# Token mixing of two FFNs moved from VectorE and GpSimd into TensorE's sums

### What is the reference?

```python
h = _layernorm(x) * (1 + cb) + sb
x_prev = jnp.concatenate([zeros, h[:, :-1, :]], axis=1)
xr = mu_r * h + (1.0 - mu_r) * x_prev
xk = mu_k * h + (1.0 - mu_k) * x_prev
r = sigmoid(einsum('btc,dc->btd', xr, W_r))
k = einsum('btc,dc->btd', xk, W_k)
x = x + gb * (r * einsum('btc,dc->btd', square(relu(k)), W_v))
```

### What was edited?

w_now = mu * W and w_before = W - w_now are made once, on GpSimd. The receptance and key products are each made of two matmuls that add up in the bank: h with w_now, and h shifted by one token with w_before. The differences and the mixed copies go, and with them their semaphores. The gate of the FFN waits for the sum of the batch before, since its output tile is no longer written earlier. The counts of dummy matmuls ahead of the receptance products go from 20 to 7 (first batch) and from 28 to 7 (last).

```diff
-BUSY_FIRST = {..., T_R0: 20, ...}
-BUSY_LAST = {..., T_R1: 28, ...}
+BUSY_FIRST = {..., T_R0: 7, ...}
+BUSY_LAST = {..., T_R1: 7, ...}
...
+            def mix_weights():
+
+                pool.wait_ge(s["late_loaded"], 16 * N_LATE)
+                for n in range(2):
+                    for j in range(2):
+                        nc.gpsimd.tensor_scalar(w_now[:, n, j], ffn_w[:, n, j], ffn_mu[:, n, j:j + 1], None,
+                                                ALU.mult).then_inc(s["mix_step"], 1)
+                pool.wait_ge(s["mix_step"], 4)
+                nc.gpsimd.tensor_tensor(w_before[:, :, :, :], ffn_w[:, :, 0:2], w_now[:, :, :, :], ALU.subtract)\
+                    .then_inc(s["mix_step"], 1)
...
-                elif T == T_DIFF0 and not first:
-                    diff(0, b)
...
-                elif T == T_DIFF1 and not last:
-                    diff(1, b)
...
             def ffn_r(n, b, dst):
-                pe.wait_ge(s[f"mix{n}_done"], 2 * b + 1)
-                by_tile(dst, mix_r[n], ffn_w[:, n, 0], f"r{n}_ps")
+                if isinstance(b, int) and b == 0:
+                    pe.wait_ge(s["mix_step"], 5)
+                pe.wait_ge(s[f"hc{2 * n}_done"], b + 1)
+                h = h_ch[2 * n]
+                for t in range(NT):
+                    out = dst[:, P * t:P * (t + 1)]
+                    pe.matmul(out, h[:, 1 + P * t:1 + P * (t + 1)], w_now[:, n, 0], start=True, stop=False)
+                    mm = pe.matmul(out, h[:, P * t:P * (t + 1)], w_before[:, n, 0], start=False, stop=True)
+                mm.then_inc(s[f"r{n}_ps"], 1)
 
             def ffn_k(n, b, dst):
                 pe.wait_ge(s[f"r{n}_done"], b + 1)
-                pe.wait_ge(s[f"mix{n}_done"], 2 * (b + 1))
-                pe.matmul(dst[:, :], ffn_w[:, n, 1], mix_k[n], start=True, stop=True).then_inc(s[f"k{n}_ps"], 1)
+                pe.matmul(dst[:, :], w_now[:, n, 1], h_ch[2 * n][:, 1:], start=True, stop=False)
+                pe.matmul(dst[:, :], w_before[:, n, 1], h_ch[2 * n][:, 0:L],
+                          start=False, stop=True).then_inc(s[f"k{n}_ps"], 1)
...
-            def mix(n, b, dst, j):
-
-                dve.wait_ge(s[f"diff{n}_done"], b + 1)
-                nc.vector.scalar_tensor_tensor(dst[n], h_diff[n], ffn_mu[:, n, j:j + 1], h_ch[2 * n][:, 0:L],
-                                               ALU.mult, ALU.add).then_inc(s[f"mix{n}_done"], 1)
...
             def ffn_gate(n, b, src):
 
+                dve.wait_ge(s[("x2_done", "x4_done")[n]], b)
                 dve.wait_ge(s[f"r{n}_done"], b + 1)
```

More of the change, by code:

```diff
@@ L71 @@
 T_HC0 = 61
-T_DIFF0 = 62
-T_MIX0 = 64
 T_R0 = 66
@@ L108 @@
 T_HC2 = 189
-T_DIFF1 = 190
-T_MIX1 = 192
 T_R1 = 194
@@ L115 @@
 assert T_OUT < PERIOD * DEPTH
-BUSY_FIRST = {T_UZG: 4, T_X1: 30, T_HC0: 28, T_R0: 20, T_K0: 5, T_KV0: 8, T_HC1: 34, T_Q: 6, T_K: 5, T_ROW: 40}
-BUSY_LAST = {T_OC: 7, T_X3: 5, T_HC2: 36, T_R1: 28, T_K1: 5, T_KV1: 10}
+BUSY_FIRST = {T_UZG: 4, T_X1: 30, T_HC0: 28, T_R0: 7, T_K0: 5, T_KV0: 8, T_HC1: 34, T_Q: 6, T_K: 5, T_ROW: 40}
+BUSY_LAST = {T_OC: 7, T_X3: 5, T_HC2: 36, T_R1: 7, T_K1: 5, T_KV1: 10}
 def build(nc, x, w_in, w_norm, b_in, w_x, b_x, w_dt, b_dt, w_out, b_out, f0, c0T, wmod0,
@@ L165, in build @@
         ffn_mu = sb("ffn_mu", [P, 2, 2])
+        w_now = sb("w_now", [P, 2, 2, D])
+        w_before = sb("w_before", [P, 2, 2, D])
         mod = sb("mod", [P, 2, 5, D])
@@ L202, in build @@
         h_ch = [sb(f"h_ch{n}", [P, 1 + L]) for n in range(3)]
-        h_diff = [x_hat[1][:, :, :].rearrange("p t c -> p (t c)"), x_hat[3][:, :, :].rearrange("p t c -> p (t c)")]
-        mix_k = h_diff
         ffn_out = [sb(f"ffn_out{n}", [P, NT, D]) for n in range(2)]
-        mix_r = [t[:, :, :].rearrange("p t c -> p (t c)") for t in ffn_out]
         r_tanh = [sb(f"r_tanh{n}", [P, L]) for n in range(2)]
@@ L237, in build @@
         modrow_ps modcol_ps mod_ready gate_step modrow_done mod_stored w_scaled bias_exp
-        w_turn_ps w_turn_done w_fold_ps neg_filled ones_loaded
+        w_turn_ps w_turn_done mix_step w_fold_ps neg_filled ones_loaded
         mod_loaded gb1_loaded x_loaded
@@ L244, in build @@
         scan_step y_done out_ps x1_done
-        hc0_ps hc0_done diff0_done mix0_done r0_ps r0_done k0_ps k0_done ksq0_done kv0_ps kv0_done x2_done
+        hc0_ps hc0_done r0_ps r0_done k0_ps k0_done ksq0_done kv0_ps kv0_done x2_done
         hc1_ps hc1_done q_ps q_full k_ps k_full v_ps v_done
@@ L251, in build @@
         oc_ps oc_done wo_ps x3_done
-        hc2_ps hc2_done diff1_done mix1_done r1_ps r1_done k1_ps k1_done ksq1_done kv1_ps kv1_done
+        hc2_ps hc2_done r1_ps r1_done k1_ps k1_done ksq1_done kv1_ps kv1_done
         x4_done out_stored waited""".split()
@@ L473, in inv_std @@
                                         ALU.pow).then_inc(s[f"ln{n}_rs"], 1)
[L475 to L480, removed]
             def rest(n, b):
@@ L541, in stage @@
                     if isinstance(b, int) and b == 1:
-                        pool.wait_ge(s["mix0_done"], 2)
+                        pool.wait_ge(s["hc0_done"], 1)
                     pool.wait_ge(s["ln0_hat"], NT * (b + 1))
@@ L567, in stage @@
                                             ALU.add).then_inc(s["xh_done"], 1)
+                    if first:
+                        mix_weights()
                 elif T == T_GATE0:
@@ L1118, in ffn_gate @@
                     .then_inc(s[f"kv{n}_done"], 1)
[L1120 to L1124, removed]
             def stage(b, q, T):
@@ L1177, in stage @@
                     rms_sum(b)
[L1178 to L1181, removed]
                 elif T == T_SCAN:
@@ L1203, in stage @@
                         .then_inc(s["x1_done"], 1)
[L1204 to L1207, removed]
                 elif T == T_KV0 + 1:
@@ L1215, in stage @@
                         .then_inc(s["x3_done"], 1)
[L1216 to L1219, removed]
                 elif T == T_KV1 + 1:
```

### Where does the old version spend its time?

How to read it: one execution, slowest core, us unless ns; L and a number is a source line. 1 busy time by engine, 2 the same in 40 slices (tenths; PEclk the granted TensorE clock), 3 DMA queues, 4 the chain that set the end, 5 groups by cost and what they waited for, 6 DMA issues and landing times.

```text
span 551.2 us, 15181 instructions
## 1 busy us (share of the span) xinstructions
PE 457.8 (83%) x6070; PEld 265.2 (48%) x6070; DVE 385.4 (70%) x1061; ACT 286.5 (52%) x523; POOL 233.0 (42%) x366
## 2 busy tenths in 40 slices
PE   7677566878889888898989897989897986889886
PEld 3465343345345544454445544544554553444464
DVE  5664448697788987889687759995888675764222
ACT  1022501756573658456844666567647763564521
POOL 3314635635551666166715573567245403211110
PEclk9799877879886989599968797989689998978799
DMA  5200470271128004700471025401540171000000
GB/s 135 76 20 1 112 113 2 93 115 43 27 89 116 27 2 132 114 29 4 130 108 36 3 74 118 82 4 56 115 62 3 56 146 32 22 9 2 2 25 20
DMA packets 40772, 32.45 MB, mean 59 GB/s; under 512 B 7157, under 2 KB 39414, under 8 KB 40702
## 3 DMA queue, kind: packets, MB, share of 16 engines
q1 hardware_dynamic: 36782, 29.18, 24.8%
q10 hardware_dynamic: 3920, 2.31, 2.1%
HBM read 19.43 MB, written 11.56 MB: 56 GB/s over the span
## 4 chain that ended last, share of the span: by engine, by line
PE 43%; DVE 23%; issue 12%; POOL 11%; ACT 4%; DMA 3%; SPq 3%; POOLq 0%; DVEq 0%; ACTq 0%
PE pv_bank L864 9%; DVE row_max L1139 8%; PE col_bank L840 5%; PE row_bank L822 5%; PE end L767 4%; PE front L767 4%; POOL rstd L472 3%; SPq L339 2%; PE end L876 2%; DMA q_stack<-max_rows 2%; PE front L948 2%; PE front L761 2%; DVE stats L991 2%; DVE x_hat L1006 2%; PE row_bank L805 2%
## 5 line engine op out<-in xcount | busy, mean ns | idle before, releaser
L1139 DVE TENSOR_REDUCE row_max<-row_bank 128x1 f32<-128x384 f32 (+3 forms) x448 | 183.7, 452 | 81.5 <-PE row_bank L805 80.5
L678 ACT ACTIVATE probs<-col_bank 128x512 f32<-128x512 f32 x288 | 167.0, 593 | 114.5 <-PE col_bank L805 113.2
L822 PE MATMUL row_bank<-k_stack,q_stack 48*64 48x512 bf16 (+7 forms) x1024 | 125.3, 325 | 26.6 <-DVE row_max L1139 24.4
L840 PE MATMUL col_bank<-q_stack,k_stack 51*64 51x512 bf16 (+7 forms) x1024 | 125.6, 325 | 14.4 <-DMA q_stack<-max_rows 7.2
L864 PE MATMUL pv_bank<-probs,v_aug 128*32 128x256 f32 (+3 forms) x1536 | 99.1, 357 | 0.0
L822 PEld LDWEIGHTS row_bank<-k_stack,q_stack 48*64 48x64 bf16 x1024 | 41.0, 111 | 110.9 <-DVE row_max L1139 68.5
L805 PE MATMUL row_bank<-mask_row,identb 64*64 64x128 bf16 (+1 forms) x576 | 67.5, 231 | 0.0
L805 PE MATMUL col_bank<-mask_col,identb 64*64 64x128 bf16 (+1 forms) x576 | 67.2, 230 | 0.0
L840 PEld LDWEIGHTS col_bank<-q_stack,k_stack 51*64 51x64 bf16 x1024 | 41.1, 112 | 35.0 <-ACT probs L678 14.4
L864 PEld LDWEIGHTS pv_bank<-probs,v_aug 128*32 128x32 f32 x1536 | 33.4, 112 | 25.8 <-issue 8.5
L472 POOL TENSOR_TENSOR rstd<-var_eps,neg_half 128x4 f32<-128x4 f32 x32 | 35.9, 1122 | 17.4 <-DVE var_eps L1000 15.1
(11 more groups left out here) (161 smaller groups left out, 762.3 us busy)
## 6 DMA issues: line engine op xcount, KB each, us to landing
k_stack<-k_parts SPq DMA_DIRECT2D x14, 384.0 KB, 8.2
q_parts<-qk_part SPq DMA_DIRECT2D x8, 384.0 KB, 2.9
q_stack<-q_parts SPq DMA_DIRECT2D x16, 192.0 KB
k_parts<-qk_part SPq DMA_DIRECT2D x7, 384.0 KB, 2.6
mod<-mod_rows SPq DMA_DIRECT2D x8, 320.0 KB, 3.3
x_in<-in_L_attn_x SPq DMA_DIRECT2D x8, 256.0 KB, 2.8
q_stack<-q_parts SPq DMA_DIRECT2D x16, 128.0 KB
q_stack<-max_rows SPq DMA_DIRECT2D x128, 3.0 KB
```

What stands on the lines that cost most here:

```text
L678: nc.scalar.activation(probs[:, g % 2, k], col_bank[(g + k) % 2][:, :], ACT.Exp)\
L822: pe.matmul(dst[row:row + HP, c0:c0 + size], q_stack[row:row + HALF, q, t, HP * i:HP * (i + 1)], k_stack[row:row + HALF, q, t, 0:size], st ...
L840: pe.matmul(dst[HP - row:2 * HP - row, c0:c0 + size], k_stack[row:row + KB, q, t, HP * i:HP * (i + 1)], q_stack[row:row + KB, q, t, HP * i:L],
L1139: op = nc.vector.tensor_reduce(dst[:, pair, i:i + 1], src[:, c0:c0 + HP * (i + 1)], AX_X, ALU.max)
```

### How fast was the old version?

| | us |
|---|---|
| kernel before, median of 3 | 551.44 |
| the profiled execution | 553.03 |
| its span | 551.2 |
| TensorE matmul busy | 457.8 (83%) |
| VectorE busy | 385.4 (70%) |
| ScalarE busy | 286.5 (52%) |
| GpSimd busy | 233.0 (42%) |
| GpSimd, 14 differences (L479), 1.035 each | 14.5 |
| mean granted TensorE clock | 0.876 |

### Did it help?

New time over old: 1.0227, so slower.

The changed kernel takes 560.94 us (median of 6 runs, 559.30 to 564.46); the kernel before took 548.00 us beside it (median of 6). The ratio is 1.0227, with a 95% interval of 1.0188 to 1.0265: 12.4 us slower, slower beyond its interval, and just about at the 2% line. The ratios leave out executions more than 1.5% above the fastest of their kernel and are not exactly quotients of the medians; where a ratio is given in us, it is that share of 548.00. The profiled execution took 560.31 us and its span is 558.5 us.

What follows compares the result with a forecast made beforehand. TensorE (49.1 us busy) and VectorE (46.2) were taken to have only a few us to spare in a 56 us period. The sum was 551.4 + 9 (overlapped periods) - 5 (overlap) + 1 (ends) = 556 us, range 544 to 568.

Steps and rivals of the forecast that it cites:

- the start of the sum: Time of the kernel before, 551.4 us, to which the forecast added its terms.
- The products: On TensorE, one more matmul per receptance and key product: 42.6 us added, 5.3 per batch, 2.7 per FFN.
- the overlap: Where TensorE waits anyway, part of the added matmul time was claimed to cost nothing: 5 us taken off.
- the relief: Mixes gone from VectorE (3.3 us per batch) and differences from GpSimd (about 0.7), claimed to come back: 4.0 per batch.
- seven periods: Overlapped stretch, all eight batches taken as in flight: 5.3 - 4.0 = 1.3 us lost per period, 9 us in all.
- the freed VectorE time: In TensorE's row-score loads, waiting nearly 8 us per batch for VectorE's maxima, 3.3 us per batch was to come back.
- The ends: In the serial chain, a difference and a mix (about 1.7 us) leave, two products (about 2.3) enter: +1 in all.
- the dummy matmuls: At the two ends, 34 filling matmuls go, out of time when TensorE had little else to do; no size given.
- The full periods: In overlapped periods, added TensorE work was nearly offset by freed time: 1.3 us lost each, before 5 us off in all.

Runs made afterwards that it cites:

- second trace: The kernel before, unchanged, traced again because the first trace's execution was some 5 us longer than the median of its runs; 548.38 us, span 546.6 us.

### Why was the prediction right or wrong?

The forecast was 556 us, a little slower, with a range of 544 to 568 us; 560.94 us lies in it and the direction is right. The size of the change is not: 4.6 us of slowdown were forecast and 12.4 measured, and the start of the sum, 551.44 us, lay 3.4 us above the 548.00 us of the later median, which hid a part of the miss. The sum had two large terms that were both too large. The products, with the overlap taken off, stood at 34.4 us and cost 28.1; the relief stood at 29.7 us and gave 15.6. That these errors went against each other, and so the time came out in the range, is luck.

**The main cause of the slowdown** is the second matmul that each receptance and each key product now has on TensorE. With these second matmuls left out, and all else as in the changed kernel, it took 535.75 us, 0.9715 of the kernel before; with them, 1.0227. They cost 28.1 us, while the rest of the change, the work taken off VectorE and GpSimd above all, gives back 15.6 us. The difference is the 12.4 us measured.

**The price of the products was oversized.** The forecast doubled the busy time of the old groups, 42.6 us or 2.7 per FFN, and charged seven periods with 5.3 us each, 37 us. A group made twice as long in one go does not take twice as long. These are an FFN's two products in the second trace of the kernel before, at the full clock (start us, length us):

```profile
81.26 1.16 PE L767 MATMUL front<-ffn_w,ffn_out 128*128 128x128 f32 x8
...
83.59 1.13 PE L876 MATMUL front<-x_hat,ffn_w 128*128 128x512 f32 x2
```

and in the kernel after, from the first to the last matmul of each product:

```profile
83.17 0.49 PE L873 MATMUL front<-w_now,h_ch 128*128 128x128 f32 x2
...
84.84 0.39 PE L874 MATMUL front<-w_before,h_ch 128*128 128x128 f32 x2
...
85.91 1.12 PE L879 MATMUL front<-h_ch,w_now 128*128 128x512 f32 x2
86.87 1.02 PE L880 MATMUL front<-h_ch,w_before 128*128 128x512 f32 x2
```

The receptance product grows from 1.16 to 2.06 us (83.17 to 85.23), the key product from 1.13 to 1.98 us (85.91 to 87.89): 1.75 us per FFN, 28.0 us for 16. At full clock the old groups would have held 16 x 2.29 = 36.6 us, so 8.6 us of the 42.6 were charged for joining a run that is already there, and 6.0 for half clock. The half clock shows in a key product of the second trace before, and in the granted clock of that stretch (0.50, the lower of the two levels, 1.2 GHz):

```profile
255.24 2.07 PE L876 MATMUL end<-x_hat,ffn_w 128*128 128x512 f32 x2
```

```profile
255.00:258.00 3.00, 2.99 (x24) 1.08 (x18) 1.20 (x3) 1.81 (x5) 0.71 (x1) 0.50 0.00 0
```

Four of the eight key products of the second FFN ran so, wholly or in most part, in either trace before, and none after. That the sum of 28.0 equals the 28.1 us measured is partly chance. With the second matmuls left out only in the eight FFNs that run where the pipeline fills and drains, the kernel took 543.47 us; with them left out only in the eight of the full periods, 550.74 us. By the ratios they cost 2.2 us per FFN at the ends and 1.4 in the full periods. The Trainium skill, "TensorE: Matmul & The Clock Gate", section "Single matmul latency", splits the latency of a bf16 matmul into a fixed part and a part by columns; these matmuls are float32, and a fixed part paid once for a longer run would be in line with 1.16 + 1.16 becoming 2.06.

**The step that failed is that the freed VectorE time would come back in TensorE's waits for the row maxima.** The forecast took 3.3 + 0.7 us per batch as regained, 28 us, and 1.7 us at the ends beside it. Alone, with the second matmuls left out, the relief measured 15.6 us. With two matmuls for each product it was worth about 6 us, give or take 5: the kernel before with its products made twice took 570.21 us (1.0341), the changed kernel 1.0227. The wait for the maxima did not take it up. Over the whole run TensorE's weight loads of the row scores stood idle for 109.5 us in the second trace before, 108.6 after, and 110.1 with the second matmuls left out; its matmuls waited for the maxima for 24.5, 25.4 and 24.3 us.

What shrank were short waits of other kinds, and the half clock. These are the second FFN's receptance product and the turning of the split maxima, in the second trace before, and then with the second matmuls left out:

```profile
L767 PE MATMUL end<-ffn_w,ffn_out 128*128 128x128 f32 x64 | 11.0, 324 | 4.8 <-DVE ffn_out L1109 4.8
L903 PE MATMUL turn<-identb,max_wide 128*128 128x128 bf16 x32 | 7.7, 241 | 3.2 <-POOL max_wide L512 3.2
```

```profile
L873 PE MATMUL end<-w_now,h_ch 128*128 128x128 f32 x64 | 9.3, 288 | 0.1
L906 PE MATMUL turn<-identb,max_wide 128*128 128x128 bf16 x32 | 7.9, 246 | 0.4 <-POOL max_wide L500 0.4
```

TensorE's wait for the mixed copy fell by 4.7 us and that for GpSimd by 2.8; the receptance and key products, the same number of matmuls of the same size, were busy for 36.5 us in place of 41.8, now all at full clock; the wait ahead of the second FFN's key products rose by 1.1 (1.0 to 2.1). Together that is 11.7 of the 12.6 us between the spans of these two traces. It is a reading and not a test of each item: with the products made twice beside the mixed copies, the wait for GpSimd was down to 0.4 us and most products ran at full clock too, though the 4.8 us wait for the mixed copy was still there. So what set the clock in these slots stays open. A wait that adds up to a lot over a period need not take up a saved microsecond: here the moved work had its waits in other slots.

**The ends were not even.** The forecast counted one difference and one mixed copy against two products there, +1 us, and took the rest as seven overlapped periods with all eight batches in flight. Five are in flight at most, and only four periods are full. The changed kernel is 7.4 us behind by the addition that makes x1 in batch 3 (x1 is the output of the first mixer, made once per batch; 177.10 us for 169.74 in the second trace before). TensorE's share of that is the second matmuls: with them left out everywhere, or only at the ends, this addition comes 6.7 us sooner (170.39 and 170.40). The relief's share is nothing: without the second matmuls it still does not come sooner than in the kernel before. One possible reason is seen in the trace. Before, GpSimd's difference waited for h_ch and held back the addition to x_bo behind it. With the difference gone, that addition starts while VectorE normalizes. This is VectorE in the kernel after, then GpSimd, from the timeline:

```profile
72.69 2.48 DVE L1011 TENSOR_SCALAR x_hat<-x,mean_var,rstd 128x128 f32<-128x128 f32 x4 [1.48 <-POOL rstd L467]
```

```profile
72.63 0.46 POOL L595 TENSOR_TENSOR g_bo<-bo_sb,mod 128x128 f32<-128x128 f32 x1
73.16 1.26 POOL L599 TENSOR_TENSOR x_bo<-x,g_bo 128x512 f32<-128x512 f32 x1
```

And the two in the second trace of the kernel before:

```profile
72.41 1.11 DVE L1006 TENSOR_SCALAR x_hat<-x,mean_var,rstd 128x128 f32<-128x128 f32 x4 [1.48 <-POOL rstd L472]
```

```profile
75.66 1.04 POOL L479 TENSOR_TENSOR x_hat<-h_ch 128x512 f32<-128x512 f32 x1 [3.28 <-ACT h_ch L647]
...
77.18 1.59 POOL L600 TENSOR_TENSOR x_bo<-x,g_bo 128x512 f32<-128x512 f32 x1
```

The four normalizations of batch 1 take 2.48 us for 1.11. One of them alone takes 1.42 us for 0.34; it ends at 74.51, 0.09 us after GpSimd's addition (74.42):

```profile
73.09 1.42 DVE L1011 TENSOR_SCALAR x_hat<-x,mean_var,rstd 128x128 f32<-128x128 f32 x1
```
The same happens in batch 2 (two of them take 1.69 us for 0.60), and both are there with the second matmuls left out too. If they lie on the path, which no run tests, that is an estimated 2.5 us of the relief (1.37 + 1.09) given back while the pipeline fills. The Trainium skill, "SBUF — State Buffer", section "SBUF: two separate sides", says that VectorE in some of its modes and GpSimd take a shared pair of ports by an exclusive lock, for a whole instruction; that the long one ended just behind GpSimd's agrees. Another reason may be the clock. In 117 to 170 us the granted clock was 0.84 after and 0.82 with the second matmuls left out, for 0.89 before, and TensorE was busy for 47.04 us with 670 matmuls in the latter kernel, for 45.24 us with 690 before. That points to some 2 us, but was not measured by itself.

**Right** were the direction, and that the dummy matmuls would matter little: with their old counts put back the changed kernel took 563.12 us, 1.0229 against 1.0227. The full periods came out near even, as forecast, with 1.2 us lost in four; two traces of the kernel before differ by more (224.2 and 227.7 us). What GpSimd's freed time is worth by itself was not measured.

### What carries over to other kernels?

Price work that is added to TensorE by one instance at a known clock and by how it joins a run that is already there, not by doubling the busy total of a group. Price work taken from an engine by the waits in the very slots where it stood: here the mixed copies were 26.7 us of VectorE's busy time and the differences 14.5 us of GpSimd's, and the change gave back 15.6 us for them alone and some 6 us (give or take 5) once TensorE had got more to do. And where an instruction is removed, look at what had been queued behind it: it now starts earlier, and may meet another engine.

### What did the runs show of the hardware that was not expected?

Four VectorE tensor_scalar instructions of 128x128 float32 took 2.48 us instead of 1.11 us while one GpSimd tensor_tensor of 128x512 (1.26 us) was under way: an instruction that was moved forward by 4.0 us (77.18 to 73.16) cost about its own length on another engine. Of the four, one took 1.42 us for 0.34 and ended 0.09 us after GpSimd's.

The same pair of float32 128x512 matmuls took 1.12 us or 2.07 us by the granted clock of its stretch. In the kernel before, four of the eight such pairs of the second FFN ran mostly at the lower clock; in the changed kernel none did.

The mean granted clock of TensorE was 0.893 in the second trace before, 0.896 after, 0.882 with the second matmuls left out and 0.899 in the kernel before with its products made twice: the kernels that gave TensorE more to do did not run at a lower mean clock.
